# Matmuls of zeros added to PE's waits in a kernel of convolution, attention and experts

## The diff under test

A tile of zeros, `still`, is set once on GpSimd. The helper `keep_warm(count)` issues that many matmuls of 128 x 392 fp16 zeros into the PSUM bank `py`; no engine reads the result. The calls: 40 before the first convolution; 34, 14, 4 and 8 in the second body; 38 and 24 in the last body with attention.

```diff
+        still = sb("still", [P, CK], F16)
...
+            g.memset(still[:], 0.0).then_inc(still_ready, 1)
...
+            def keep_warm(count):
+
+                pe.wait_ge(still_ready, 1)
+                for _ in range(count):
+                    mm(py[:, 0:CK], still[:, 0:P], still[:], start=True, stop=True)
...
+                alone = a is not None and m is None
+                if alone:
+                    keep_warm(34)
+
...
-                           5: when(a, lambda: turn_tokens(*turn1, [2])),
-                           6: when(a, lambda: (turn_tokens(*turn1, [3]), key_range(a, range(4, 6)))),
+                           5: when(a, lambda: (keep_warm(14 if alone else 0), turn_tokens(*turn1, [2]))),
+                           6: when(a, lambda: (keep_warm(4 if alone else 0), turn_tokens(*turn1, [3]),
+                                               key_range(a, range(4, 6)))),
...
                 experts(m, 2, {3: when(a, attention_out, a, first), 5: when(a, attention_out, a, last)}, before=1)
+                if alone:
+                    keep_warm(8)
...
                     if a is None:
+                        keep_warm(40)
 
                         pe.wait_ge(conv_ready, 1)
                     se_conv(c, 0)
...
                 if a is not None:
+                    if c is None:
+                        pe.wait_ge(y_done, m.n * NCK + 3)
+                        keep_warm(38)
                     turn_tokens(*turn2, range(NCK - 1))
                     if c is None:
                         turn_tokens(*turn2, [NCK - 1])
                         logits(a)
+
+                        pe.wait_ge(split_done, (a.n * 2 + 2) * NCK)
+                        keep_warm(24)
```

More of the change, by code:

```diff
@@ L251, in build @@
         conv_loaded = sem("conv_loaded")
+        still_ready = sem("still_ready")
         all_loaded = sem("all_loaded")
```

## The computation

```python
x = x + conv3x3(gn(x), weight * A_w) * sigmoid(conv3x3(relu(conv3x3(gn(x), se_w1)), se_w2))
t = to_tokens(x)
k = softmax(k, over tokens); context = k^T v; out = q @ context      # attn(layernorm(t))
t = t + out @ W_out + b_out
probs = softmax(layernorm(t) @ router_w.T); top 2 of 8 experts, weights normalised
t = t + tokens + sum_e combine[:, e] * (gelu(tokens @ w1[e] + b1[e]) @ w2[e] + b2[e])   # tokens = layernorm(t)
```

## Baseline

| what | value |
|---|---|
| median of 3 executions | 786.2 us (785.23 to 789.5) |
| profiled execution, its span | 786.21 us, 784.4 us |
| mean granted clock of PE | 0.944 |
| PE busy | 663.3 us (85%) |
| DVE, ACT, POOL busy | 500.4, 422.3, 242.9 us |
| PE's share of the chain that ended last | 59% |
| granted clock, 40 slices of 19.6 us | 9985699899999999999999999999999999996698 |

### Its profile

How to read it: one execution, slowest core, us unless ns; L and a number is a source line. 1 busy time by engine, 2 the same in 40 slices (tenths; PEclk the granted TensorE clock), 3 DMA queues, 4 the chain that set the end, 5 groups by cost and what they waited for, 6 DMA issues and landing times.

```text
span 784.4 us, 17364 instructions
## 1 busy us (share of the span) xinstructions
PE 663.3 (85%) x7032; PEld 405.9 (52%) x7032; DVE 500.4 (64%) x1178; ACT 422.3 (54%) x761; POOL 242.9 (31%) x382
## 2 busy tenths in 40 slices
PE   0666797799889997899889997999889988994795
PEld 0444565465556565556556555656546555553342
DVE  6655346775678567866677576865777567355653
ACT  1233463665476656565566546566556547554442
POOL 1133433332350524243252325152343235122000
PEclk9985699899999999999999999999999999996698
DMA  6450205020501214120510232120511000100011
GB/s 180 89 127 1 45 6 126 1 41 6 120 11 43 44 37 96 42 45 3 130 29 15 46 78 53 42 46 7 125 42 29 18 7 2 42 2 1 15 28 41
DMA packets 6511, 36.48 MB, mean 47 GB/s; under 512 B 1248, under 2 KB 1824, under 8 KB 5536
## 3 DMA queue, kind: packets, MB, share of 16 engines
q1 hardware_dynamic: 5152, 28.96, 16.6%
q0 software_dynamic: 1280, 6.42, 3.5%
HBM read 21.19 MB, written 6.42 MB: 35 GB/s over the span
## 4 chain that ended last, share of the span: by engine, by line
PE 59%; DVE 16%; ACT 13%; issue 4%; POOL 4%; DMA 2%; SPq 0%; DVEq 0%; ACTq 0%; POOLq 0%
PE pz L1297 9%; PE py L1281 6%; PE pc L1281 5%; PE pt L1156 5%; PE pc L1110 4%; PE pc L1144 4%; PE pt L1071 4%; ACT split L565 4%; ACT hid L607 3%; PE pb L1207 2%; PE pc L1318 2%; ACT L607 2%; PE pt L1247 2%; PE pb L1318 2%; DVE ss L830 2%
## 5 line engine op out<-in xcount | busy, mean ns | idle before, releaser
L607 ACT ACTIVATE hid<-pz 128x392 f32<-128x392 f32 x256 | 122.7, 503 | 71.4 <-PE pz L1297 69.1
L1297 PE MATMUL pz<-split,w 128*128 128x392 f16 x512 | 129.7, 340 | 23.2 <-ACT hid L607 14.7
L457 POOL TENSOR_TENSOR split_tok<-xln,split_tok 98x512 f16<-98x512 f32 x64 | 78.3, 1249 | 125.1 <-ACT split_tok L556 125.1
L980 DVE TENSOR_TENSOR hg<-pb,hid 128x392 f32<-128x392 f32 x128 | 72.1, 564 | 41.2 <-PE pb L1318 25.0
L980 DVE TENSOR_TENSOR hg<-pc,hid 128x392 f32<-128x392 f32 x128 | 71.9, 561 | 36.0 <-ACT hid L607 23.7
L438 POOL TENSOR_TENSOR xp<-xf,xp 64x784 f16<-64x784 f32 x30 | 48.1, 1634 | 146.2 <-ACT xp L514 146.2
L1297 PEld LDWEIGHTS pz<-split,w 128*128 128x128 f16 x512 | 35.6, 99 | 86.6 <-ACT hid L607 53.0
L575 ACT ACTIVATE expk<-pt 98x512 f32<-98x512 f32 x64 | 37.4, 596 | 54.8 <-PE pt L1156 54.8
L450 POOL TENSOR_TENSOR res<-res,cg 128x392 f32<-128x392 f32 x32 | 31.5, 1016 | 110.5 <-DVE cg L920 110.5
L1281 PE MATMUL pc<-hg,all 128*64 128x392 f32 x256 | 56.7, 522 | 9.0 <-DVE hg L980 9.0
L835 DVE TENSOR_TENSOR xln<-xc,root 98x504 f32<-98x504 f32 x64 | 48.8, 798 | 18.9 <-POOL root L477 18.6
(11 more groups left out here) (213 smaller groups left out, 1236.8 us busy)
## 6 DMA issues: line engine op xcount, KB each, us to landing
xf<-in_x SPq DMA_DIRECT2D x14, 784.0 KB, 8.2
res<-in_x SPq DMA_DIRECT2D x16, 392.0 KB, 11.4
out_y<-t POOLq DMA_DIRECT2D x16, 392.0 KB, 4.3
xs<-xp SPq DMA_DIRECT2D x8, 420.5 KB, 3.9
xs<-xp SPq DMA_DIRECT2D x8, 413.2 KB, 5.4
zsh<-zt SPq DMA_DIRECT2D x72, 12.7 KB
all<-in_pack SPq DMA_DIRECT2D x1, 907.5 KB, 10.0
xf<-in_x SPq DMA_DIRECT2D x2, 448.0 KB, 6.1
```

The lines of the kernel that those rows point to most:

```text
L457: g.tensor_tensor(split_tok[:, t, C:P], xln[:, t, :], split_tok[:, t, 0:C], ALU.subtract).then_inc(done, 1)
L607: s.activation(hid[j % 4][:], pz[j % 2][:, 0:CK], ACT.Gelu, scale=1.0 / (TS * WS)).then_inc(h_act, 1)
L980: v.tensor_tensor(hg[j % 4][:], pw[j % 2][:, 0:CK], hid[j % 4][:], ALU.mult).then_inc(hg_ready, 1)
L1297: last = mm(pz[h][:, 0:CK], w1_16[:, part, p, :], split2[m.par][:, o:o + CK], start=(part == 0), stop=(part == 1))
```

## Expected

It took LayerNorm on VectorE and GpSimd, a softmax over the keys on PE and the router on VectorE to set the order. Sum: 4 + 1.5 + 3 - 1.3, about 7 us; likeliest 779 us, range 773.5 to 785.

## On the chip

Run time stayed within half a per cent, down by 0.32%.

The changed kernel takes 785.19 us, the median of 20 executions from 781.49 to 788.45; the kernel before takes 787.85 us beside it (784.4 to 790.07). The ratio is 0.9968 with a 95% interval of 0.9955 to 0.9981, so the change gains about 2.5 us.

What follows compares the result with a forecast made beforehand.

Steps and rivals of the forecast that it cites:

- The 14 zeros: Second body, ahead of the turn at 66.58 us: they cost about 2.3 us, of which 1 comes back through faster turns.
- The keys: Second body's key loop: at full clock a chunk falls from about 2.07 to 1.17 us; some 6.5 us saved, 4 counted.
- strongest way to slower: Clock drops between groups, the 14 take 4.6 us at half clock, keys gain nothing: near 791 us; chance of slower 0.08.
- The centring after attention: 16 matmuls of 2.62 us ahead of 98 to 101 us; with what follows, about 1.5 us saved at full clock.
- The last body: Last body with attention: logits and the expert matmuls behind the router together save 3 us.
- the step that put full clock into the logits: Last body with attention: the logits, 2.85 us and on the path, fall to about 1.6 us.
- the experts behind the router: Last body with attention: the expert matmuls behind the router save up to 2 us more.
- The 40 ahead of the first convolution: Issued while PE waits for the image, its granted clock already 1.00: they should neither win nor cost.

## Looking back

### Why the prediction was wrong

The prediction was 779 us, and it came out at 785.19: the right direction with less than half the gain. The main cause is that the second body, where the prediction had most of its gain, nets nothing: with its four groups alone the kernel took 0.9997 of the time before. What is left is the last body: with its two groups alone the kernel took 0.9970, as much as the whole change (0.9968). The whole change without its 14 zeros took 0.9951 (783.71 against 787.17 us), so even then the gain is half of the 7 us.

- **The 14 zeros were said to cost 2.3 us at full clock, 1.3 net. This is the step that failed first.** They stand on the path, behind an idle time of PE of 3.51 us and one key range, and run at a granted clock of 0.50 from 68 to 72 us; they take 4.57 us of the chain of waits. From that key range to the second pass of key products the kernel takes 11.1 us instead of 7.4, so 3.8 us net. Without them, the second body's other groups alone took 0.9958 instead of 0.9997, which is 2.8 us less (785.21 against 788.04 us).
- **The keys were said to run at full clock afterwards, for 4 us net.** The clock that the 14 had raised was lost again at 80 us, behind turns and waits in which PE was busy for 59 to 70% of the time, just as the key loop began; the loop then kept PE busy in 6.00 of 6.00 us and still stood at 0.50 until about 90 us. From the second key products to the first fold of the context the loop took 14.6 us instead of 16.5. That is 1.9 us back. In three kernels with nothing added ahead of the keys the same instructions took 13.1 us (only the last body's two groups), 15.9 (only its 24) and 16.6 (only the 8 behind the keys). So this saving lies within the loop's spread, and even it does not pay for the 14. The prediction took the clock of the next body's keys, 0.59 us for a sum, as what a run of zeros some microseconds ahead would bring; that was the wrong step behind the 4 us. Its strongest way to slower had the keys gain nothing as well, and the 14 at 4.6 us was right there; 791 us didn't come, because the last body and the centring still gained.
- **The centring after attention was said to save 1.5 us.** The two centrings took 3.6 us instead of 5.3 in the trace of the whole change, so the size was right; it was 3.6 in all five traces with the 8, and 5.3 to 6.6 in the three without. Without the 14, the stretch from the second key range to the convolution falls from 37.7 to between 35.6 and 36.0 us in three kernels with the 8. It also came to 35.7 in one without any zeros there and to 38.9 in another, and the 8 alone were timed at 0.9994 (0.9975 to 1.0013): what the 8 bring is seen in the rows and not shown by the times.
- **The last body was said to save 3 us, 1.2 of them in the logits.** The logits take 2.83 us before and after. The 38 end 1.52 us ahead of the first of four turns, whose gaps are 0.28 to 1.03 us, and the clock falls from 0.97 (715 to 722 us) to 0.50 (722 to 727 us) before the logits begin at 725.3 us. So the step that put full clock into the logits failed, and its 1.2 us are missing. From the end of the centring to the logits it is 13.3 us with and without them. The rest, up to 2 us in the experts behind the router, came as forecast: from the logits to the turning of the weights 15.76 us in all four kernels with the 24, and 17.1 to 18.4 us in the four without. The 24 alone were timed at 0.9987 (0.9968 to 1.0006), so that the 38 add nothing is seen in the rows and not settled by the times.
- **The 40 ahead of the first convolution were said to be neutral, as the clock there was full already.** They were neutral, but that reason was wrong and the hit is luck. The first 48 matmuls of the convolution took 3.53 us before and 2.20 behind the 40; the 1.3 us that they won went into the wait for a copy by DMA that the next matmuls read, 1.55 us instead of 0.17. The 40 end at 23.8 us, the convolution starts at 26.07, and its last operand lands on the path: 14.6 us from the first GroupNorm average to that point, 14.5 before. No run leaves out the 40 alone.

In terms of the sum, in the trace: 3.8 us lost, 1.9 and 1.0 won back up to the convolution, and 2.2 won at the end, instead of 1.3 lost against 4, 1.5 and 3. The trace's 1.3 us are not the timed 2.5 us: the profiled execution was the slowest of the 20, its first matmul came 1.25 us later than before, and from the second body's convolution to the logits of the seventh image, where nothing was added, it took 533.8 us instead of 531.6.

What stays open is why the clock stayed at 0.50 for some 10 us in a loop that kept PE busy, while it rose at the end of the 14 zeros (0.50 at 70 to 72 us, 1.00 at 74 to 76). The same loop is at full clock in the next body, where it comes in at full clock; no run here tells these apart.

### What to carry to other kernels

Put idle-time matmuls only where the trace shows a wait that is longer than they take at half clock, and count them at the clock of the matmuls just ahead of them: 14 on the path cost 4.6 us, while 24 in a wait on VectorE cost nothing and won 2.2. In these traces they won in what PE did next after them on the path, not in a loop some microseconds later; look at the granted clock of the stretch itself, and drop each group whose following rows don't get shorter (the 38 here). Where runs of the same kernel differ by 7 us, take one group out at a time and compare the stretches, not the spans, and see first how much a stretch varies where nothing was changed (the key loop here by 3.5 us, from 13.1 to 16.6).

### What the runs showed of the hardware

The clock of a stretch varies between executions without any change to it. The key loop of the second body took 16.5, 13.1, 15.9 and 16.6 us in four kernels (before, the last body's two groups alone, the 24 alone, the 8 alone) whose PE instructions are the same up to the loop's end. In the second of them the clock rose at about 79 us, in the first at about 89. The bodies behind vary too, with nothing changed in them: from the logits of the second body's image to those of the seventh image, six steps, most take 85.0 to 86.6 us and one or two in each trace 87.5 to 87.7. In the whole change and in the kernel with the last body's two groups alone one such long step has a granted clock of 0.98 (375 to 461 us), where before has 1.00. The stretches of the kernel with the last body's groups alone, columns as above:

```profile
72.00:78.00 6.00, 5.37 (x43) 4.00 (x42) 4.84 (x13) 1.68 (x3) 0.00 (x0) 0.50 0.00 0
78.00:80.00 2.00, 2.00 (x22) 1.69 (x22) 0.00 (x0) 0.60 (x1) 0.00 (x0) 0.68 0.00 0
80.00:86.00 6.00, 5.25 (x72) 3.94 (x69) 4.11 (x16) 2.39 (x4) 0.00 (x0) 1.00 0.01 3
```

On this the Trainium skill, page "TensorE: Matmul & The Clock Gate", Part 1, section "What's actually happening", states that one kernel shows different numbers of slow matmuls from run to run, depending on the gate's phase at its start. The traces agree in that the loop's time varies (13.1 to 16.6 us), and that the first 48 matmuls of the first convolution took 3.53 to 4.11 us in the six kernels with nothing ahead of them; that a phase is the cause isn't shown by them.

A row that is busy throughout need not be at full clock: from 82 to 88 us of the whole change PE was busy in 6.00 of 6.00 us at 0.50. And ahead of the first change the row of the granted clock shows 1.00, while the 40 zeros from 15.64 us on took 8.16 us, 0.204 us each, against 0.171 for the 34 (5.80 us). By that rate some 1.3 us (an estimate, 8.16 less 40 times 0.171) were lost at the start. That is as much as the convolution's first 48 matmuls lost before (3.53 us against 2.20), so the 1.00 shown at the start of these traces isn't the clock that the first matmuls got.
